# Seventeen extra constant products on TensorE in the second element's grouped attention

## The diff under test

A helper multiplies the rounded identity (`idR`) with the constant tile of identity and masks (`cR`, 384 columns) into bank 7; nothing reads the results. It is called in four places of TensorE's program: three products after the second element's first round of scores, three after its second, eight after its third, and three after the transposes of the maxima. Ahead of the first three stands a wait on an earlier semaphore, the copy of bank 7's last reader.

```diff
+            def constant_products(n):
+
+                for _ in range(n):
+                    pe.matmul(bank(7, 0, 3 * P), idR, cR[:, :], start=True, stop=True)
...
             pe_untranspose_gate(pe, 0)
             pe_scores_shared(pe, a2, 3)
+            pe.wait_ge(g["x2Tsb"], 2)
+            constant_products(3)
             pe_scores_shared(pe, a2, 4)
+            constant_products(3)
             pe_scores_shared(pe, a2, 5)
+            constant_products(8)
             pe_maxrows(pe, a2, 1, 4)
+            constant_products(3)
             pe_scoresT_shared(pe, a2, 3)
             f_gT(0)
             pe_scoresT_shared(pe, a2, 4)
```

## The computation

```python
q = rmsnorm(apply_rope(q, cos, sin), qn_w)      # 16 query heads of 8
k = rmsnorm(apply_rope(k, cos, sin), kn_w)      # 4 key heads
k = jnp.repeat(k, rep, axis=2); v = jnp.repeat(v, rep, axis=2)
scores = jnp.einsum('bthd,bshd->bhts', q, k) / np.sqrt(HD)
scores = jnp.where(causal[None, None], scores, -jnp.inf)
attn = jax.nn.softmax(scores, axis=-1)
out = jnp.einsum('bhts,bshd->bthd', attn, v)
gate = jax.nn.sigmoid(out @ Wg + bg)
x = x + (out * gate).reshape(batch, seq, DIM) @ Wo + bo
h2 = rmsnorm(x, ln2_w)
top1 = jnp.argmax(h2 @ Wr + br, axis=-1)        # then one of 8 experts per token
```

## The kernel as it stood

| | before |
|---|---|
| median of 3 runs | 322.68 us |
| the profiled execution's own time | 323.39 us |
| its span in the trace | 321.4 us |
| TensorE busy | 294.7 us (92%) |
| VectorE busy | 237.8 us (74%) |
| ScalarE busy | 192.9 us (60%) |
| mean granted TensorE clock | 0.98 |

### One profiled run, no edit

The page is one execution under the profiler, slowest core; times in us unless marked ns, Lnnn a source line. Parts: engine busy times, 40 slices in busy tenths (PEclk is TensorE's granted clock), DMA queues, the critical chain, the costliest instruction groups (busy, mean ns, idle before and its releaser), DMA issues.

```text
span 321.4 us, 7713 instructions
## 1 busy us (share of the span) xinstructions
PE 294.7 (92%) x3082; PEld 236.0 (73%) x3082; DVE 237.8 (74%) x445; ACT 192.9 (60%) x429; POOL 156.8 (49%) x154
## 2 busy tenths in 40 slices
PE   8989989798998999999999999899797879999992
PEld 5867756476687898989988888788574658767761
DVE  5986646788868888888768779876469547487576
ACT  1766697667567777887568878731770383344210
POOL 5501154200049999989858787992159005234000
PEclk9999999999999999999999999999999599998998
DMA  7500000000000000019000000000000000000000
GB/s 252 205 2 0 1 3 2 2 0 0 0 2 3 2 4 2 2 41 409 10 4 2 2 2 2 3 2 2 4 2 0 0 2 0 2 0 0 0 17 18
DMA packets 1923, 8.10 MB, mean 25 GB/s; under 512 B 344, under 2 KB 600, under 8 KB 1632
## 3 DMA queue, kind: packets, MB, share of 16 engines
q1 hardware_dynamic: 1600, 7.08, 5.7%
q10 hardware_dynamic: 288, 0.53, 0.5%
HBM read 7.34 MB, written 0.26 MB: 24 GB/s over the span
## 4 chain that ended last, share of the span: by engine, by line
PE 70%; DVE 12%; ACT 10%; issue 3%; DMA 2%; POOL 1%; DVEq 0%; SPq 0%; ACTq 0%
PE ps L1056 13%; PE ps L952 9%; PE ps L939 7%; PE ps L941 4%; ACT sa_pt L658 3%; DVE stats L680 3%; PE ps L614 3%; PE ps L728 3%; PE ps L1192 2%; PE ps L1076 2%; PE ps L1241 2%; PE ps L1195 2%; PE ps L1193 2%; PE ps L730 2%; PE ps L729 2%
## 5 line engine op out<-in xcount | busy, mean ns | idle before, releaser
L386 POOL TENSOR_TENSOR probs<-probs,rc 128x768 f32<-128x768 f32 x62 | 89.7, 1467 | 45.9 <-DVE rc L2019 45.8
L2004 DVE TENSOR_REDUCE negmax<-ps 128x1 f32<-128x768 f32 x64 | 58.8, 954 | 16.8 <-PE ps L941 16.6
L1535 ACT ACTIVATE probs<-ps,negmax 128x768 f32<-128x768 f32 x64 | 57.2, 898 | 20.2 <-DVE negmax L2004 20.2
L952 PE MATMUL ps<-ident,probs 64*128 64x64 f32 x768 | 58.7, 225 | 1.0 <-DVE probsT L2013 0.9
L952 PEld LDWEIGHTS ps<-ident,probs 64*128 64x128 f32 x768 | 53.1, 138 | 4.0 <-issue 1.4
L2013 DVE COPY probsT<-ps 128x512 f32<-128x512 f32 x56 | 36.1, 681 | 0.0
L1056 PE MATMUL ps<-probsT,vc 128*64 128x128 f32 x512 | 35.0, 279 | 0.0
L939 PE MATMUL ps<-kc_hi,q_hi 64*128 64x512 f32 x64 | 31.2, 488 | 1.3 <-ACT probs L1535 1.3
L680 DVE TENSOR_REDUCE stats<-ps 128x4 f32<-128x1024 f32 (+1 forms) x24 | 28.1, 1218 | 5.2 <-PE ps L512 3.9
L1056 PEld LDWEIGHTS ps<-probsT,vc 128*64 128x64 f32 x512 | 27.3, 136 | 5.3 <-issue 2.6
L441 POOL TENSOR_TENSOR xm_lo<-mask_rows,h2T_lo 128x512 fp32r<-128x512 f32 x8 | 13.0, 1637 | 33.9 <-ACT mask_rows L1684 33.9
(11 more groups left out here) (271 smaller groups left out, 756.1 us busy)
## 6 DMA issues: line engine op xcount, KB each, us to landing
w_raw<-d_we SPq DMA_DIRECT2D x1, 2048.0 KB, 8.6
w_raw<-d_we SPq DMA_DIRECT2D x1, 1024.0 KB, 10.6
wA<-d_a SPq DMA_DIRECT2D x1, 768.0 KB, 4.6
wkv_raw<-d_wkv ACTq DMA_DIRECT2D x1, 512.0 KB, 7.5
ctx_tok<-d_ctx SPq DMA_DIRECT2D x1, 512.0 KB, 6.9
wkv_raw<-d_wkv SPq DMA_DIRECT2D x1, 512.0 KB, 8.1
xq_w<-d_wq SPq DMA_DIRECT2D x1, 512.0 KB, 8.6
xout_w<-d_wout SPq DMA_DIRECT2D x1, 512.0 KB, 9.4
```

The source lines that it names most:

```text
L386: pool.tensor_tensor(p, p, rc[:, k:k + 1].to_broadcast([P, KT * P]), ALU.mult).then_inc(s_done, 1)
L952: return pe.transpose(out, pr[rows, (slot * KT + kt) * P:(slot * KT + kt + 1) * P], ident[rows, rows])
L1535: A.activation(pr[:, slot * 768:slot * 768 + 768], ps[:, 2 * u:2 * u + 2, :].rearrange("p a b -> p (a b)")[:, 0:768], ACT.Exp, bias=negmax ...
L2004: V.tensor_reduce(negmax[:, k:k + 1], ps[:, 2 * u:2 * u + 2, :].rearrange("p a b -> p (a b)")[:, 0:768], X, ALU.max, negate=True).then_inc ...
```

## Measured

New time over old: 0.9939, so faster.

| | before | after |
|---|---|---|
| median | 323.03 us (12 runs) | 320.94 us (12 runs) |
| range | 321.72 to 324.23 us | 320.65 to 322.96 us |
| the profiled execution's own time | 323.39 us | 322.96 us |
| its span | 321.4 us | 320.9 us |
| its mean granted TensorE clock | 0.980 | 0.986 |

The ratio of the times is 0.9939, with a 95% interval from 0.9916 to 0.9961: faster by 0.6%. The execution that was profiled after the change is the slowest of its twelve, so its span says less of the change than its stages do.

The account below looks back on a forecast made before the run. The prediction took a slow-clocked TensorE to pace the second pass; first exponential near 253.0, two exponentials 1.94 us and the copy 0.38 us gave 255.4 instead of 257.31, about 1.9 us gained. Likeliest 320.8 us, 8 in 10 for 319.2 to 322.7.

Parts of the forecast that it names:

- The second pass is paced by a slow TensorE.: Second pass before the change: TensorE clock at 0.50, a 512-column product taking 0.43 us against 0.23 us before the fall.
- the second round's start: Second pass: the second round's exponentials were to start near 255.4 us instead of 257.31.
- the first exponential: Second pass: was to start near 253.0 us, after four full-speed products with their drain, about 1.2 us.
- the gated copy: Second pass, before the second round's exponentials: was to take 0.38 us, beside 1.94 us for two exponentials.
- About 1.9 us gained: From the second round's exponentials on, the chain was to run as before, about 1.9 us earlier, small delay included.
- The three products before the third round's scores delay the maxima by 0.1 us.: First pass: these products reach about 0.15 us past their wait, so the last maxima start perhaps 0.1 us later.
- The fall behind 288 us stays "at about the same cost": Second clock fall, 0.52 from 288 us, behind other thin TensorE work: untouched by the change, its cost about the same.
- A thin stretch around the first router's masks may bring a new fall: Around the router's masks: one more fall costing about 1.7 us, time 323.2 us or more; slower by over 0.3%: 0.07.
- the longer fall: Part of the slower case: added to the 1.7 us fall and 0.1 us delay to reach 323.2 us or more.

## Afterwards

### Why the prediction came true in its time, and where a step of it missed

**The main cause.** The change keeps TensorE's clock from falling in the second pass of the second element's grouped attention. In the trace of before, TensorE stood idle for 2.0 us between the last scores and the transposes of the maxima, the granted clock fell from 1.00 to 0.50 (2.4 to 1.2 GHz) at about 250.5 us, and stayed there until about 257.4. In the trace of after, the clock is 1.00 throughout, a 512-column product takes 0.23 us instead of 0.43, and the first expert product starts 1.97 us earlier. The medians differ by 2.09 us (323.03 to 320.94; ratio 0.9939, interval 0.9916 to 0.9961).

**It is the clock, not the products or their order.** The kernel before, unaltered, shows it: 5 of 44 executions happened to keep a mean clock of 0.994 or more, and they took 320.67 to 321.22 us, much the time of the changed kernel when it keeps its clock (320.65 to 320.96 us). The change does not make such an execution faster by much, if at all; it makes it usual, 8 of 12 instead of 5 of 44. And with the same seventeen products cut to 8 partitions, in the same places and TensorE just as busy in the trace, the clock fell and the median was 323.67 us, ratio 1.0013 (0.9982 to 1.0044).

**What each fall costs.** Traces that differ in one fall price it. With the eight products after the third round alone, the clock was low only at the very end, and that execution took 320.65 us. With the other nine alone it was also low from 251.4 to 254.8 us: the second round's exponentials began 1.44 us later, and the execution took 1.43 us longer, so what the second pass loses reaches the end in full. The profiled execution of before lay 1.98 us behind the eight alone at the first expert product (269.40 against 267.42 us) and 2.78 us behind at the output products of the second token tile (295.17 against 292.39): its second fall, from 288.1 us, cost 0.80 us more, and the two together make up the 2.74 us between the times (323.39 and 320.65). The profiled execution of after lay level with the eight alone at the first expert product and 2.32 us behind at the second tile: its second fall, from 284.5 us, accounts for the 2.31 us between the times (322.96 and 320.65).

The executions of the kernel before have mean clocks from 0.978 to 0.998. The Trainium skill bears on this scatter: "TensorE: Matmul & The Clock Gate", section "What's actually happening", has the moment at which the clock changes follow a timing of its own, which does not restart with the kernel, so that it varies between runs of one kernel. The range of mean clocks fits this, but that the moment itself varies between runs of one kernel is not shown, since each was traced once: the fall of the second pass begins at about 250.5 us in the kernel before and also in the run that adds four products behind it and none in it, and near 251.4 us in the run without the eight products, where the transposes of the maxima start 0.4 us later.

**Step by step.**

- *"The second pass is paced by a slow TensorE."* Right. Once TensorE is at full speed, ScalarE's exponentials pace it: the second round's start at 255.39 us by the chain, for which 255.4 was forecast, instead of 257.31. Two small misses on the way to it cancel: the first exponential starts at 253.17 us for 253.0, and the gated copy between takes 0.28 us for 0.38.
- *About 1.9 us gained.* Right in size: 1.97 us at the first expert product. A clock of 0.50 for 6.8 us did not cost half of 6.8 us, since the exponentials take over as the limit (ScalarE busy for 2.00 of 2 us from 254 us after the change, for 1.38 before). In the Trainium skill's "TensorE: Matmul & The Clock Gate", section "Terms", the penalty is the throttled time times the share of the clock that is missing, about 3.4 us for 6.8 us by an estimate from it; the measured 1.97 us decides, and the rule came out too high here.
- *The three products before the third round's scores delay the maxima by 0.1 us.* Not shown. The six maxima took 7.02 us between their first start and last end, against 6.93, but 7.00 also with those three left out. The transposes of the maxima did start 0.1 us later (249.82 against 249.72), with the eight alone too.
- *The fall behind 288 us stays "at about the same cost".* Wrong, and this is the step that failed. It was read from one execution as if it belonged to the kernel. In the profiled execution after the change the second fall is longer, from 284.5 to 291.4 us against 288.1 to 291.5, and costs 2.3 us instead of 0.8; it gives back 1.5 of the 1.97 us. In the traces with the eight products alone, without the eight, over 8 partitions, and with four more products just ahead of that stretch it is not there at all. So the profiled pair shows a gain of only 0.43 us in its own times (323.39 to 322.96), and the median's closeness to the forecast is in part luck: the sum took the second pass's gain off the median of three, 322.68 us, and held this fall fixed, while an execution of the changed kernel that kept a second fall of 0.8 us would take about 321.5 us (an estimate: 320.65 and 0.80), and 8 of 12 took 320.65 to 320.96 us.
- *A thin stretch around the first router's masks may bring a new fall, for 323.2 us or more.* It did not: the clock is 1.00 from 260 to 282 us in the profiled execution. The price does not add up from the figures that were given, either: 320.8, 1.7 for a fall and 0.1 of delay make 322.6 us, and the longer fall that was to bring the rest had no figure.

**What stays open.** How much of the 2.09 us between the medians comes from the second fall's being rarer or less dear, since its cost is known only for the traced executions. Of the slower third of the changed kernel's executions (321.45 to 322.96 us), the slowest loses its time to the second fall; the other three, at 321.45 to 321.54 us, would fit a second fall of 0.8 us, but none of them was traced. Four products put ahead of that stretch left such executions as frequent (three of ten at 321.43 to 321.61 us), and without the seventeen the clock fell there in spite of them. Nor is it settled which of the seventeen are needed: with the eight alone the ratio is 0.9948 (0.9922 to 0.9974), with the other nine alone 0.9944 (0.9923 to 0.9966). With the nine alone the clock still fell, but it was back at 1.00 before 255.0 us.

### What to carry to other kernels

Where TensorE's granted clock falls behind an idle stretch that another engine sets, products of constants in that stretch can keep it up at almost no cost (here the next products started 0.1 us later). Over 128 partitions they did so here, over 8 they bought nothing, and nothing between was tried. Count the gain on the chain behind the stretch, up to the next engine's pace, not as half of the slow time: here 6.8 us at half clock cost 1.97 us. And where a clock falls in some executions and not in others, compare many executions by their mean clock before reading a single pair of traces.

### What the runs showed of the hardware

- Products over 8 partitions keep TensorE busy in the trace and still let the clock fall: 1.00 us busy of 1.00 from 248 to 249 us, then 0.50 from 252 us. They take as long as those over 128: 334 ns in the median for 384 columns, as in the run with eight of them over 128 (335 ns). So the busy share in a profile is no sign that the clock will hold. Their weight loads took 182 ns, against 188 ns over 128 partitions; the Trainium skill's "TensorE: Matmul & The Clock Gate", section "LDWEIGHTS (loading the stationary operand)", has the time follow the columns and not the partitions, and the trace agrees but for 6 ns.
- A mean clock below 1 need not cost anything. With four more products in the second stretch, the mean was 0.993, and the clock was low from 314.7 us to the end, where TensorE has no work left (its last product starts at 312.3 us); the execution took 321.06 us.
